# Two attention layers on 32 graphs: the scores of both steps and the attended products as one block at a turn's beginning

### Which function is being tuned?

```python
h = relu(layernorm(x))
# layer 0: 8 heads of 64, its own norm with gamma and beta in front, x stays as residual
q, k, v = split((layernorm(h) * gamma + beta) @ w_qkv.T)
p = softmax(where(adj | eye, q @ k.T * 64 ** -0.5, -1e6))
x = x + (p @ v) @ w_out.T + b_out
# layer 1: 4 heads of 64
h = relu(layernorm(x))
p = softmax(where(adj, (h @ Wq) @ (h @ Wk).T * 64 ** -0.5, -big))
x = x + (p @ (h @ Wv)) @ Wo + bo
```

### Which lines change?

From turn 3 on, a turn begins with the scores of the even step, attended and the scores of the odd step, in this order and with no job between them. The three attended parts go to the first head bank and both job banks (`attended_bank`), not to two head banks and one job bank. The queries and keys of pairs 1 to 3 of graph n+1 are made at the end of turn n, not in turn n+1; both v0 jobs lie behind turn1, then turn0, qk1, out1, qk1. The transposes of the odd step come before the queries, in the same turn. The jobs' banks change with that. On ScalarE the attended copies stand between the exponentials of the even step; VectorE's and GpSimd's lists are reordered alike (scale0 and the statistics of the input at the turn's end). Turn 2 is written out and keeps nearly its old order. In the last round, reciprocals come earlier and out0 and attended use other banks. The arithmetic is the same.

```diff
     JOBS = {
-        ("v0", 0): (0, 0, 0), ("qk0", 1): (0, 0, 0), ("qk0", 2): (0, 1, 0), ("qk0", 3): (0, 2, 0),
-        ("turn0", 0): (0, 4, 1),
-        ("out0", 0): (1, 0, -1), ("v1", 0): (1, 1, -2), ("turn1", 0): (1, 2, -1), ("v0", 1): (1, 1, 0),
-        ("out1", 0): (1, 0, -3), ("qk1", 0): (1, 3, -1), ("qk1", 1): (1, 4, -1), ("qk0", 0): (1, 1, 1),
+        ("out0", 0): (1, 0, -1), ("v1", 0): (1, 1, -2), ("turn1", 0): (1, 2, -1), ("v0", 0): (1, 0, 0),
+        ("v0", 1): (1, 1, 0), ("turn0", 0): (1, 3, 1), ("qk1", 0): (1, 4, -1), ("out1", 0): (1, 0, -3),
+        ("qk1", 1): (1, 1, -1), ("qk0", 1): (0, 1, 0), ("qk0", 2): (0, 2, 0), ("qk0", 3): (0, 4, 0),
+        ("qk0", 0): (1, 0, 1),
     }
...
+        def attended_bank(n, part):
+            if n == G and part < 2:
+                return jobs[0]
+            return (head_bank[0], jobs[0], jobs[1])[part] if NEW <= n < G else attended[part]
...
+            # GpSimd
+            for n in range(NEW, G):
                 S = STEPS * n
+                add_bias1(n - 2)
+                add_bias0(n - 1)
+                for h in range(HEADS):
+                    normalize(S, h)
+                normalize(S + 1, 0)
+                normalize(S + 1, 1)
+                scale1(n - 1)
+
+                pool.wait_ge(h1_written, n)
+                normalize(S + 1, 2)
...
                 scale0(n + 2)
...
+            # ScalarE
+            for n in range(NEW, G):
                 S = STEPS * n
                 exps(S, 0)
                 exps(S, 1)
                 exps(S, 2)
+                attended_high(n, 0)
                 exps(S, 3)
+                attended_high(n, 1)
                 exps(S, 4)
+                attended_high(n, 2)
+                exps(S, 5)
+                for h in range(5):
+                    exps(S + 1, h)
                 job(n, ("v1", 0))
+                exps(S + 1, 5)
+                for h in range(4):
+                    copy_turned(S, h)
+                job(n, ("turn1", 0))
...
+            # VectorE
+            for n in range(NEW, G):
                 S = STEPS * n
                 take_scores(S, (0, 1, 2, 3, 4, 5))
                 invert(S, 0)
                 invert(S, 1)
                 invert(S, 2)
+                attended_low(n, 0)
+                make_mask1(n - 1)
+                invert(S, 3)
+                attended_low(n, 1)
+                invert(S, 4)
+                attended_low(n, 2)
+                take_scores(S + 1, (0, 1))
+                invert(S, 5)
+                take_scores(S + 1, (2, 3, 4, 5))
+                invert(S + 1, 0)
+                invert(S + 1, 1)
+                job(n, ("out0", 0))
+                norm1_moments(n)
+                invert(S + 1, 2)
+                invert(S + 1, 3)
+                invert(S + 1, 4)
+                norm1_apply(n - 1)
...
+            # TensorE
+            for n in range(NEW, G):
                 S = STEPS * n
                 score(S)
-                job(n, ("qk0", 2) if n == 2 else ("v0", 0))
-                turn_probs(S - 1)
-                if n > 2:
-                    job(n, ("qk0", 1))
-                    job(n, ("qk0", 2))
-                job(n, ("qk0", 3))
-                job(n, ("turn0", 0))
-                S = STEPS * n + 1
                 attend(n)
-                score(S)
+                score(S + 1)
                 job(n, ("out0", 0))
                 job(n, ("v1", 0))
-                turn_probs(S - 1)
+                turn_probs(S)
                 job(n, ("turn1", 0))
-                if n == 2:
-                    job(n, ("qk0", 0))
-                else:
-                    job(n, ("v0", 1))
-                    if n < G - 1:
-                        job(n, ("out1", 0))
+                job(n, ("v0", 0))
+                job(n, ("v0", 1))
+                job(n, ("turn0", 0))
                 job(n, ("qk1", 0))
+                job(n, ("out1", 0))
                 job(n, ("qk1", 1))
-                if n > 2:
-                    job(n, ("qk0", 0))
-                if n == G - 1:
-                    job(n, ("out1", 0))
+                turn_probs(S + 1)
+                job(n + 1, ("qk0", 1))
+                job(n + 1, ("qk0", 2))
+                job(n + 1, ("qk0", 3))
+                job(n, ("qk0", 0))
```

More of the change, by code:

```diff
@@ L102, in job_exists, with step_of @@
         return exists(g) and not (g == G - 1 and j[0] in ("out0", "turn1", "qk1", "v1", "out1"))
-    FIRST_BANKS = {(0, ("qk0", 2)): 3, (0, ("turn0", 0)): 1, (0, ("qk0", 0)): 0, (1, ("qk0", 1)): 1, (2, ("v0", 0)): 1}
+    FIRST_BANKS = {(-1, ("turn0", 0)): 4, (-1, ("qk0", 0)): 1,
[5 rows of a table added]
+    def step_of(j, n):
+        return 0 if j == ("turn0", 0) and n < NEW else JOBS[j][0]
     def bank_of(j, n=None):
@@ L116, in graph_attention, with bank_jobs_at @@
              (2, ("turn0", 0)), (2, ("out0", 0)), (2, ("v1", 0)), (2, ("turn1", 0)), (2, ("qk0", 0)),
[1 row of a table removed]
-    ORDER += [(n, j) for n in range(3, LAST_TURN + 1) for j in JOBS if job_exists(n, j)]
[1 row of a table added]
+    for turn in range(NEW, LAST_TURN + 1):
+        for made in JOBS:
+            graph = turn + 1 if made in (("qk0", 1), ("qk0", 2), ("qk0", 3)) else turn
+            if job_exists(graph, made):
+                ORDER.append((graph, made))
+    def bank_jobs_at(b, n, j):
+        return sum(1 for m, other in ORDER[:ORDER.index((n, j))] if bank_of(other, m) == b)
     def bank_jobs_before(n, j):
@@ L123, in bank_jobs_before_step @@
     def bank_jobs_before_step(S, b):
-        return sum(1 for n, j in ORDER if bank_of(j, n) == b and STEPS * n + JOBS[j][0] < S)
+        return sum(1 for n, j in ORDER if bank_of(j, n) == b and STEPS * n + step_of(j, n) < S)
     def filled(n, j):
@@ L476, in _ @@
             weights_low(WO1_ALL)
-            for n in range(2, G):
-                S = STEPS * n
[L480 to L486, removed]
+            normalize(4, 0)
+            normalize(4, 1)
+            normalize(4, 2)
+            scale0(4)
+            normalize(4, 3)
+            normalize(4, 4)
+            normalize(4, 5)
+            add_bias0(1)
+            add_bias1(0)
+            normalize(5, 0)
+            normalize(5, 1)
+            scale1(1)
+            pool.wait_ge(h1_written, 2)
+            pool.wait_ge(h0T_low, 4)
+            normalize(5, 2)
+            normalize(5, 3)
+            normalize(5, 4)
+            normalize(5, 5)
+            for n in range(NEW, G):
+                S = STEPS * n
+                add_bias1(n - 2)
                 add_bias0(n - 1)
-                add_bias1(n - 2)
-                S = STEPS * n + 1
-                normalize(S, 0)
-                normalize(S, 1)
+                for h in range(HEADS):
+                    normalize(S, h)
+                normalize(S + 1, 0)
+                normalize(S + 1, 1)
                 scale1(n - 1)
                 pool.wait_ge(h1_written, n)
[L495 to L499, removed]
+                normalize(S + 1, 2)
+                normalize(S + 1, 3)
+                normalize(S + 1, 4)
+                normalize(S + 1, 5)
+                scale0(n + 2)
             S = STEPS * G
@@ L639, in _ @@
             job(2, ("v0", 1))
-            for n in range(2, G):
+            exps(4, 0)
+            exps(4, 1)
+            exps(4, 2)
+            copy_turned(3, 0)
+            job(2, ("qk0", 2))
+            for h in range(1, HEADS):
+                copy_turned(3, h)
+            job(2, ("qk0", 3))
+            exps(4, 3)
+            exps(4, 4)
+            attended_high(2, 1)
+            exps(4, 5)
+            attended_high(2, 2)
+            job(2, ("turn0", 0))
+            for h in range(5):
+                exps(5, h)
+            job(2, ("v1", 0))
+            exps(5, 5)
+            for h in range(3):
+                copy_turned(4, h)
+            job(2, ("turn1", 0))
+            for h in range(3, HEADS):
+                copy_turned(4, h)
+            job(2, ("qk0", 0))
+            job(2, ("qk1", 0))
+            job(2, ("qk1", 1))
+            for h in range(HEADS):
+                copy_turned(5, h)
+            job(3, ("qk0", 1))
+            job(3, ("qk0", 2))
+            job(3, ("qk0", 3))
+            for n in range(NEW, G):
                 S = STEPS * n
@@ L672, in _ @@
-                S = STEPS * n + 1
-                exps(S, 0)
-                exps(S, 1)
                 exps(S, 2)
+                attended_high(n, 0)
                 exps(S, 3)
+                attended_high(n, 1)
                 exps(S, 4)
+                attended_high(n, 2)
+                exps(S, 5)
+                for h in range(5):
+                    exps(S + 1, h)
                 job(n, ("v1", 0))
[L679 to L683, removed]
@@ L684, in _ @@
-                if n == 2:
-                    job(n, ("qk0", 0))
-                else:
-                    job(n, ("v0", 1))
+                exps(S + 1, 5)
+                for h in range(4):
```

(190 more changed lines are left out.)

44 lines of the change are left out of this document (11 added, 33 removed), and 7 rows, old and new, of tables (FIRST_BANKS, ORDER).

### Where does the old version spend its time?

The page is one execution under the profiler, slowest core; times in us unless marked ns, Lnnn a source line. Parts: engine busy times, 40 slices in busy tenths (PEclk is TensorE's granted clock), DMA queues, the critical chain, the costliest instruction groups (busy, mean ns, idle before and its releaser), DMA issues.

```text
span 1095.4 us, 28749 instructions
## 1 busy us (share of the span) xinstructions
PE 1085.8 (99%) x9912; PEld 981.3 (90%) x9912; DVE 866.4 (79%) x3046; ACT 815.7 (74%) x2379; POOL 557.1 (51%) x656
## 2 busy tenths in 40 slices
PE   9999999999999999999999999999999999999998
PEld 8898898988999888989889998889898899988987
DVE  7888787888887887878888878878788888787554
ACT  6787776776777867767768778677677687786765
POOL 5765544645545545346455455453464544554533
PEclk9999999999999999999999999999999999999999
DMA  5010011011011010110110110101101101100000
GB/s 181 24 37 16 25 33 35 14 36 35 23 35 35 14 36 24 34 36 13 35 35 24 35 34 14 35 23 35 36 13 35 35 23 35 33 16 25 23 11 30
DMA packets 47774, 34.88 MB, mean 32 GB/s; under 512 B 19472, under 2 KB 46864, under 8 KB 47632
## 3 DMA queue, kind: packets, MB, share of 16 engines
q1 hardware_dynamic: 47344, 33.04, 10.5%
q10 hardware_dynamic: 288, 0.00, 0.0%
HBM read 24.64 MB, written 8.39 MB: 30 GB/s over the span
## 4 chain that ended last, share of the span: by engine, by line
PE 90%; ACT 4%; DVE 2%; issue 1%; POOL 1%; DMA 0%; SPq 0%; DVEq 0%; POOLq 0%; ACTq 0%
PE jobs L1196 35%; PE head L1188 14%; PE head L1165 13%; PE head L1196 12%; PE head L1126 10%; PE jobs L1126 5%; PE head L1277 2%; ACT probs L534 2%; ACT probsT L543 1%; POOL probs L389 0%; DVE probs L751 0%; POOL weights_lo L382 0%; DMA weights<-in_w 0%; ACT qk_hi L575 0%; ACT attn_hi L550 0%
## 5 line engine op out<-in xcount | busy, mean ns | idle before, releaser
L389 POOL TENSOR_TENSOR probs<-probs,inverse 128x512 f32<-128x512 f32 x384 | 395.1, 1053 | 463.0 <-DVE inverse L762 416.9
L534 ACT ACTIVATE probs<-probs,shift 128x256 f32<-128x256 f32 x768 | 379.8, 497 | 90.8 <-DVE shift L751 90.8
L751 DVE CUSTOM_DVE_ANT_0 probs<-head,mask 128x256 f32<-128x256 f32 x768 | 271.3, 418 | 1.5 <-PE head L1165 1.3
L543 ACT ACTIVATE probsT<-head 128x512 f32<-128x512 f32 x384 | 195.3, 589 | 1.9 <-PE head L1188 1.8
L1188 PE MATMUL head<-identity,probs 128*128 128x128 f32 x1536 | 179.0, 273 | 0.2 <-POOL probs L389 0.2
L1188 PEld LDWEIGHTS head<-identity,probs 128*128 128x128 f32 x1536 | 170.5, 141 | 4.4 <-POOL probs L389 0.5
L534 ACT ACTIVATION_READ_ACCUMULATOR probs<-probs,shift 128x1 f32 x768 | 144.5, 188 | 0.0
L1165 PE MATMUL head<-qk_hi 64*128 64x256 f32 x768 | 117.7, 302 | 0.8 <-DVE qk_lo L839 0.7
L1126 PE MATMUL head<-probsT,values 128*64 128x256 f32 x1008 | 116.3, 382 | 1.3 <-ACT probsT L543 1.3
L835 DVE TENSOR_TENSOR qk_lo<-jobs,qk_hi 128x512 fp32r<-128x512 f32 x95 | 62.9, 687 | 68.6 <-ACT qk_hi L575 68.5
L1196 PE MATMUL jobs<-h0T_hi,weights_hi 128*128 128x256 f32 x380 | 109.1, 287 | 0.3 <-DVE h0T_lo L884 0.3
(11 more groups left out here) (132 smaller groups left out, 2702.6 us busy)
## 6 DMA issues: line engine op xcount, KB each, us to landing
x_in<-in_x SPq DMA_DIRECT2D x32, 256.0 KB, 3.0
x_again<-in_x SPq DMA_DIRECT2D x32, 256.0 KB, 2.8
out_x<-y SPq DMA_DIRECT2D x31, 256.0 KB, 2.2
adj<-in_adj SPq DMA_DIRECT2D x64, 64.0 KB, 2.7
weights<-in_w SPq DMA_DIRECT2D x8, 128.0 KB, 3.3
weights<-in_w SPq DMA_DIRECT2D x1, 768.0 KB, 8.2
weights<-in_w SPq DMA_DIRECT2D x1, 512.0 KB, 5.8
weights<-in_wo SPq DMA_DIRECT2D x1, 512.0 KB, 6.7
```

The costliest lines, as they stand in the source:

```text
L389: pool.tensor_tensor(head, head, inverse[:, S % 2, h, :].unsqueeze(2).to_broadcast([P, T, N]), ALU.mult).then_inc(probs_written, 1)
L534: last = act.activation(head, head, ACT.Exp, bias=shift[:, S % 2, h, t:t + 1], scale=-1.0, accum_out=sums[:, S % 2, h, t:t + 1])
L543: act.activation(probsT[:, S % 2, h, :, :], head_bank[h][:, :].rearrange("p (t n) -> p t n", t=T), ACT.Copy).then_inc(probsT_written, 1)
L751: last = dve.tensor_tensor_reduce(out=probs[:, k, h, t, :], in0=head_bank[h][:, t * N:(t + 1) * N], in1=mask[:, t, :], scale=-SCALE, scala ...
```

### What were the times without the change?

| what | value |
|---|---|
| time, median of 3 runs | 1097.18 us (1097.05 to 1097.35) |
| profiled execution, its time | 1097.24 us |
| its span | 1095.4 us |
| TensorE busy (PE) | 1085.8 us, 99% |
| VectorE busy (DVE) | 866.4 us, 79% |
| ScalarE busy (ACT) | 815.7 us, 74% |
| GpSimd busy (POOL) | 557.1 us, 51% |
| granted TensorE clock | 9 tenths or more in all 40 slices |
| chain of waits that ended last | PE 90%, ACT 4%, DVE 2% |
| exponentials (ACT, L534), in the stretch of 500 to 536 us | two per head, one starts every 0.49 us |
| taking the scores (DVE, L751), same stretch | two per head, one starts every 0.34 us |
| from one turn's scores of the odd step to the next | 33.5 us |

### Did it help?

The kernel now needs 1.6% more time.

The changed kernel takes 1114.49 us (1114.22 to 1114.62), against 1097.2 us before: a ratio of 1.0157, 95% interval 1.0144 to 1.017. It is slower by 17.3 us. The profiled execution's span is 1112.5 us, against 1095.4 us.

What follows compares the result with a forecast made beforehand. The prediction took TensorE, busy 99% of the span, to bound the kernel. It summed 1097 - 6 (saved entries) + 16 (wait at the transposes of h1) = 1107 us and predicted 1106 us, range 1090 to 1117.

Steps and rivals of the forecast that it cites:

- TensorE bounds the kernel, so each wait adds: TensorE, busy 99% of the span and without idle in the turn: time falls only where its stream shortens, rises by every wait.
- A wait ahead of the transposes of h1, 0.5 to 0.6 us a turn, 16 us: TensorE waits there for the second norm's late chain (x_mid, scale1) in each of 29 turns: about +16 us.
- Other waits keep 0.5 us or more: Waits for banks, attn_low ahead of out0 and h1T_lo ahead of qk1 were claimed to keep 0.5 us or more spare.
- Fewer entries save 0.2 us a turn: On TensorE, two to three costly entries into blocks of another tile shape vanish per turn: about -6 us over 29 turns.
- The strongest way to the other side: 1092 us: ScalarE and GpSimd catch up within the turn, the wait is 0.1 us, only saved entries remain; chance of faster 0.28.

### Why the prediction had the direction right and one of two waits wrong

The forecast was slower, 1106 us in a range of 1090 to 1117 us; the kernel took 1114.49 us, 17.3 us more than before. The direction held and the time lies inside the range, but the sum was made of two terms, a saving and one wait, and a second wait, as costly as the first, was missing. The wait that it had was counted with 16 us and cost 9.1 us, and this error covered most of the 9.4 us of the wait that it lacked: that the time lies in the range is in part luck.

**Main cause.** In each of 29 turns TensorE waits twice, and both waits come from GpSimd's list. The first stands ahead of the even step's scores and takes 0.50 us a turn. VectorE's norm that writes h0 (the input of layer 0's projections) now runs beside GpSimd's two residual additions and takes 2.58 us, where it needs 0.73 us when they are held back. The query subtraction behind it, which frees the first head bank for the scores, therefore comes late. In the kernel before, the norm took 1.45 us; GpSimd's normalizations ran beside it, and only one of its two instructions got long. The second wait stands ahead of the transposes of h1 (the input of layer 1's projections) and takes 0.29 us a turn, because GpSimd makes the scale of that norm, `scale1`, only behind two normalizations. The other blocks of the turn give 0.11 us back. Over the 27 turns that both traces hold in full the changed kernel loses 18.2 us, and the two ends together win 1.1 us, which leaves the 17.1 us between the spans.

Each cause was taken away by itself. With GpSimd's additions held back until h0 was written the kernel took 1105.13 us, 9.4 us less than the changed kernel. With scale1 first and all the odd step's normalizations behind h1 it took 1105.43 us, 9.1 us less. With both it took 1096.25 us, 18.2 us less, which can't be told from before (ratio 0.9993, 0.9984 to 1.0002). That kernel still had all of TensorE's, ScalarE's and VectorE's new orders, so the loss lies in GpSimd's list and in what it runs beside. With scale1 put just ahead of two normalizations, these ran beside the norm that writes h1, which took 2.16 us instead of 0.73 us, and the kernel took 1147.91 us: the same contention, now on the chain that TensorE waits for.

**"TensorE bounds the kernel, so each wait adds": right.** The turn grew by 0.68 us, and the blocks' differences sum to just that.

**"A wait ahead of the transposes of h1, 0.5 to 0.6 us a turn, 16 us": right in mechanism, too large.** It measured 0.29 us a turn in the changed kernel, and its removal gave 9.1 us. Two normalizations ahead of scale1 were named rightly: scale1 started 0.37 us later than before, counted from the odd scores, where 0.65 us were forecast. x_mid was forecast 0.4 us late and was 0.10 us late; the last attended copy on ScalarE started 0.18 us behind the start of the odd scores, against 0.12 us before, where 0.3 us later was forecast. Part of the difference is the wait that the forecast missed: TensorE stood still at the even scores while ScalarE and VectorE went on. With that wait taken away, 3.06 us lay between the starts of the two transposes, 0.44 us more than in the kernel before.

**"Other waits keep 0.5 us or more": wrong, and the step that failed.** The forecast held that all other waits, those for banks among them, have 0.5 us or more to spare. But a bank's release kept TensorE waiting for 0.50 us in every turn, and 9.4 us went when this was taken away. The count gave the norm that writes h0 no more time than it had in another neighbourhood (mean of one of its two instructions 723 ns over the kernel before, 1209 ns in the changed one). It did not ask what GpSimd does at the time to which the instruction moves. The kernel before showed the same effect in plain sight: there the pair of instructions that write relu_x, the same shape, took 2.22 us beside GpSimd's normalizations, and in the changed kernel, where GpSimd runs only two instructions of 0.20 us then, 0.66 us. These are the two timelines, before and after:

```profile
528.84 2.22 DVE L794 TENSOR_SCALAR relu_x<-x_in,moments 128x256 f32<-128x256 f32 x2
```

```profile
532.64 0.66 DVE L841 TENSOR_SCALAR relu_x<-x_in,moments 128x256 f32<-128x256 f32 x2
```

So the change took the contention away from relu_x, where nobody waited for VectorE, and gave it to the norm of h0, with a bank's release right behind it.

**"Fewer entries save 0.2 us a turn": too large, and wrong in where.** With both waits taken away, a turn was 33.56 us, 0.06 us longer than before, and 0.15 us of it was what is left of the wait for h1. So the reordering itself saves about 0.1 us a turn. Scores next to attended save nothing: attended takes 5.33 and 5.34 us, and with both waits taken away the two blocks of scores took 2.39 and 2.34 us, against 2.39 and 2.35 us before. What saved is the transposes of h0 behind value blocks (0.53 to 0.36 us) and the two value blocks side by side (0.12 us). Layer 1's queries and out1 took 0.10 to 0.14 us more, and the transposes of h1 0.06 us. In the whole time nothing was left to measure.

**"The strongest way to the other side: 1092 us": did not come.** It needed the wait at h1 to shrink to 0.1 us by itself; with all of the waits in each turn gone but 0.15 us, the time was still 1096.25 us, since the saving was half of what was forecast. Its own terms, 6 us saved and 0.1 us of waiting in 29 turns, add up to 1094 us, not 1092 us, and the forecast's sum to 1107 us, not the 1106 us given.

**ScalarE is not the cause.** The copies of attended between the exponentials stayed where they were in the run of 1096.25 us.

### What carries over to other kernels?

When a reordering moves an instruction, ask what the neighbour engine runs at its new time; a duration is only good for the same neighbourhood. Look in the trace for one operation with two lengths (min against max, or a mean that differs from line to line at one shape): here that was contention, and it was harmless only as long as nobody waited for the slow one. In a kernel where one engine is full, compare a turn block by block from start to start, since here the modelled ends hid gaps of 0.3 us that the list of waits did not name. And take each cause away by itself: the longer wait of 0.50 us a turn was worth hardly more than the shorter of 0.29 us (9.4 against 9.1 us), as part of it would have gone at the next wait anyway.

### What did the runs show of the hardware?

A VectorE tensor_scalar from SBUF to SBUF, 128x256 float32, took 0.36 to 0.41 us alone. Beside a GpSimd tensor_tensor with two SBUF inputs it took up to 1.38 us: two in 2.58 us beside two additions of 1.30 and 1.35 us, two in 2.16 us beside normalizations. GpSimd hardly lost: its additions took 1.30 and 1.28 us with no such neighbour. In the first case each VectorE instruction ended 0.15 us behind one of GpSimd's (502.71 against 502.56 us, 504.01 against 503.86 us). In the Trainium skill, "SBUF — State Buffer", section "Who interferes with whom", VectorE and GpSimd share a pair of ports that is locked for an instruction's whole length, so that the second to come is blocked until the first ends. By that rule the trace agrees: GpSimd was first by 0.17 us at the additions and by 0.07 us at the normalizations, and it was VectorE that got long. One instruction fits less well: in the kernel before, the first of the pair that writes h0 started 0.25 us before a normalization's end (516.62 against 516.87 us) and still took its usual 0.41 us.

It held for two SBUF inputs as well, which the same section of the Trainium skill names beside the tensor_scalar. In the run with all odd normalizations behind h1, the subtraction that writes h0T_lo took 1.40 us beside a normalization. In the changed kernel, with GpSimd idle, it took 0.69 us:

```profile
620.19 1.40 DVE L932 TENSOR_TENSOR h0T_lo<-h0T,h0T_hi 128x512 fp32r<-128x512 f32 x1 [0.70 <-ACT h0T_hi L609]
```

```profile
527.80 0.69 DVE L931 TENSOR_TENSOR h0T_lo<-h0T,h0T_hi 128x512 fp32r<-128x512 f32 x1 [0.70 <-ACT h0T_hi L608]
```

A subtraction with one input in PSUM did not suffer: in the run of 1096.25 us one started at 628.79 us, 0.01 us behind a GpSimd addition of 1.30 us, and took its usual 0.69 us.

```profile
628.79 0.69 DVE L883 TENSOR_TENSOR qk_lo<-head,qk_hi 128x512 fp32r<-128x512 f32 x1
...
628.78 1.30 POOL L461 TENSOR_TENSOR weights<-x_mid,bias_rows 128x512 f32<-128x512 f32 x1 [0.96 <-DVE h L857]
```
